# Unrolling every engine loop of a fused AdaLN attention and mixture-of-experts kernel

**Profiler page.** How to read it: one execution, slowest core, us unless ns; L and a number is a source line. 1 busy time by engine, 2 the same in 40 slices (tenths; PEclk the granted TensorE clock), 3 DMA queues, 4 the chain that set the end, 5 groups by cost and what they waited for, 6 DMA issues and landing times.

```text
span 959.5 us, 17480 instructions
## 1 busy us (share of the span) xinstructions
PE 819.3 (85%) x5259; PEld 376.0 (39%) x5260; DVE 642.9 (67%) x1580; ACT 507.3 (53%) x1026; POOL 297.3 (31%) x317
## 2 busy tenths in 40 slices
PE   5887878897899889979997999789977889868996
PEld 2443332233324333343333333333332232338996
DVE  2432987579768977896779677966895587133443
ACT  2114048536763676367636763675365757515663
POOL 2523322503350335033503350335032011033564
PEclk9999999999999999999999999999999999997999
DMA  4205003200430042004200520051005102274441
GB/s 116 81 15 156 25 12 118 68 17 19 140 89 24 12 151 77 22 11 160 68 22 11 168 59 22 11 174 54 22 1 185 37 24 65 56 229 113 127 131 50
DMA packets 64908, 70.61 MB, mean 74 GB/s; under 512 B 8627, under 2 KB 56392, under 8 KB 64864
## 3 DMA queue, kind: packets, MB, share of 16 engines
q1 hardware_dynamic: 60960, 60.85, 21.7%
q0 software_dynamic: 3328, 8.41, 2.4%
q10 hardware_dynamic: 576, 0.79, 0.3%
HBM read 35.96 MB, written 23.84 MB: 62 GB/s over the span
## 4 chain that ended last, share of the span: by engine, by line
PE 36%; issue 25%; DVE 14%; POOL 13%; ACT 8%; DMA 1%; POOLq 1%; SPq 1%; ACTq 0%; DVEq 0%
PE bank L1217 8%; PE bank L1171 6%; PE bank L1201 5%; DVE negmax L1553 5%; PE bank L982 5%; POOL out L774 4%; ACT exps L898 3%; PE bank L1003 3%; POOL rstd L646 2%; PE bank L1034 2%; DVE stats L1355 2%; DVE scores_m L1380 2%; ACT norm L798 2%; PE bank L966 2%; POOL q_blocks L663 1%
## 5 line engine op out<-in xcount | busy, mean ns | idle before, releaser
L898 ACT ACTIVATE exps<-bank 128x512 f32<-128x512 f32 x512 | 292.5, 596 | 241.4 <-PE bank L1201 239.2
L1553 DVE TENSOR_REDUCE negmax<-bank 128x1 f32<-128x512 f32 x512 | 333.6, 683 | 91.1 <-PE bank L1171 90.3
L1171 PE MATMUL bank<-k_packed,q_pairs 128*128 128x512 bf16 x512 | 199.7, 394 | 46.5 <-DVE negmax L1553 44.5
L1201 PE MATMUL bank<-q_pairs,k_packed 128*128 128x512 bf16 x512 | 198.5, 392 | 25.9 <-ACT exps L898 19.3
L646 POOL TENSOR_TENSOR rstd<-vareps,minus_half 128x4 f32<-128x4 f32 x40 | 40.8, 1019 | 432.5 <-DVE vareps L1369 432.5
L1217 PE MATMUL bank<-exps,vones 128*32 128x512 f32 x1024 | 139.9, 618 | 5.3 <-ACT yT L903 5.3
L1171 PEld LDWEIGHTS bank<-k_packed,q_pairs 128*128 128x128 bf16 x512 | 49.3, 97 | 225.1 <-DVE negmax L1553 156.4
L1201 PEld LDWEIGHTS bank<-q_pairs,k_packed 128*128 128x128 bf16 x512 | 50.3, 100 | 129.2 <-ACT exps L898 85.6
L1380 DVE TENSOR_TENSOR scores_m<-bank,table 128x1024 f32<-128x1024 f32 x64 | 78.1, 1224 | 27.9 <-PE bank L982 27.3
L982 PE MATMUL bank<-q_blocks,kT 64*128 64x512 f32 x256 | 71.7, 639 | 6.5 <-DVE scores_m L1380 5.8
L663 POOL TENSOR_TENSOR q_blocks<-qT,table 128x1024 f32<-128x1024 f32 x32 | 59.7, 1896 | 19.9 <-ACT qT L825 19.9
(11 more groups left out here) (167 smaller groups left out, 1061.4 us busy)
## 6 DMA issues: line engine op xcount, KB each, us to landing
k_packed<-packed_rows SPq DMA_DIRECT2D x32, 256.0 KB, 2.8
q_pairs<-packed_rows SPq DMA_DIRECT2D x128, 64.0 KB, 2.5
q_blocks<-slots SPq DMA_DIRECT2D x40, 192.5 KB, 2.4
packed_rows<-parts SPq DMA_DIRECT2D x24, 256.0 KB
packed_rows<-parts SPq DMA_DIRECT2D x8, 384.0 KB
packed_rows<-parts SPq DMA_DIRECT2D x24, 128.0 KB
x<-in_x SPq DMA_DIRECT2D x8, 256.0 KB, 2.9
rows<-modulation SPq DMA_DIRECT2D x8, 256.0 KB, 7.9
```

What stands on the lines that cost most here:

```text
L898: nc.scalar.activation(exps[:, w % EXP_RING, j, :], bank[:, 2 + m % 2, :], ACT.Exp, scale=SCALE).then_inc(exp_ready, 1)
L1171: mm(bank[:, a % 2, :], tile(q_pairs[:, g, j], t), k_part(g, j), start=True, stop=True)\
L1201: mm(bank[:, 2 + m % 2, :], tile(k_part(g, j), t), q_pairs[:, g, j], start=True, stop=True).then_inc(s2_mm, 1)
L1553: V.tensor_reduce(negmax[:, g, j, t:t + 1], bank[:, a % 2, :], AX, ALU.max, negate=True)\
```

**Starting point.**

| what | value |
|---|---|
| time, median of 3 runs | 963.11 us (962.31 to 963.2) |
| profiled execution: its own time, its span | 961.29 us, 959.5 us |
| TensorE busy (matmul) | 819.3 us, 85% |
| VectorE, ScalarE, GpSimd busy | 642.9, 507.3, 297.3 us |
| granted TensorE clock, mean | 0.971 |
| instruction queues q8 and q14 | 24 packets of together 0.39 MB, 20 packets of together 0.16 MB |
| instructions executed, as recorded | 17480 |

**Task.**

```python
def reference(x, ...):                       # x: (8, 512, 128) float32
    sa, ca, ga, sb, cb, gb = modulation(c)   # per batch row
    h = layernorm(x) * (1 + ca) + sa
    x = x + ga * linear_attention(h)         # silu(q), silu(k), rope, causal mask, gate, layernorm, Wo
    h = layernorm(x) * (1 + cb) + sb
    # feed-forward branch, 16 heads of 8, tokens pooled over the batch for the experts
    y = h + softmax_attention(layernorm(h) * w1n + b1n)
    logits = (layernorm(y) * w2n + b2n) @ gate_w + gate_b
    expert = argmax(logits)                  # one of 8 experts for each of 4096 tokens
    z = gelu(xf @ w1[expert]) @ w2[expert]
    return x + gb * (y + z)
```

**Change tried.** Each `Fori` on an engine becomes a Python loop, so the body is emitted once for each iteration; what was computed from the loop's register becomes a constant. Nothing else differs: the order of the work on each engine and the sizes stay.

```diff
@@ sync
-            with sp.Fori(1, B - 2) as i:
+            for i in range(1, B - 2):
                 softmax_row(i, True, True, True)
...
-            with sp.Fori(1, SLOT_TILES // RING) as k:
+            for k in range(1, SLOT_TILES // RING):
                 for r in range(RING):
                     sp.wait_ge(out_stored[r], 16 * k)
                     load_z(k * RING + r, r)
@@ gpsimd
-            with pool.Fori(1, B - 2) as i:
+            for i in range(1, B - 2):
                 roots[:] = [(i - 1) * (LNS + 1) + so_far, 0]
                 softmax_row(i - 1, i + 1, i + 2)
...
-            with pool.Fori(0, SLOT_TILES // RING) as k:
+            for k in range(0, SLOT_TILES // RING):
                 for r in range(RING):
                     scatter_out(k * RING + r, r)
@@ scalar
-            with act.Fori(1, B - 2) as i:
+            for i in range(1, B - 2):
                 softmax_row(i, i + 1, finish(i - 1), values(i), branch(i + 1), inputs(i + 2))
...
-            with act.Fori(0, SLOT_TILES // RING - 1) as k:
+            for k in range(0, SLOT_TILES // RING - 1):
                 for r in range(RING):
                     copy_z(k * RING + r + 1, r + 1)
                     activate(k * RING + r, r)
@@ tensor
-            with pe.Fori(1, B - 2) as i:
+            for i in range(1, B - 2):
                 softmax_row(i, i + 1, True, True, finish(i - 1, True), values(i, True), branch(i + 1),
                             outputs(i, True), inputs(i + 2, i))
...
-            with pe.Fori(1, SLOT_TILES // RING - 1) as k:
+            for k in range(1, SLOT_TILES // RING - 1):
                 for r in range(RING):
                     transpose_z(k, r + 1)
                     up(k * RING + r, r, False)
                     down(k * RING + r - 1, r - 1, False)
@@ vector
-            with dve.Fori(1, B - 2) as i:
+            for i in range(1, B - 2):
                 steps[:] = [(i - 1) * DVE_STEPS + so_far, 0]
                 softmax_row(i, i + 1, finish(i - 1), branch(i + 1), outputs(i), inputs(i + 2))
...
-            with dve.Fori(1, SLOT_TILES // RING - 1) as k:
+            for k in range(1, SLOT_TILES // RING - 1):
                 for r in range(RING):
                     copy_w1(k * RING + r + 2, r, False)
                     gate_y(k, r, False)
```

**Effect.** Faster: a run takes 0.73% less time than it did.

The changed kernel took 954.96 us (median of 6 runs, 952.31 to 956.64); the kernel before took 962.19 us (6 runs, 959.9 to 963.2). The ratio is 0.9927, 95% interval 0.9906 to 0.9949: about 7 us faster. The profiled execution of the changed kernel took 952.31 us with a span of 950.4 us, 9.1 us under the span of before.

A forecast was written before the change was run, and what follows sets the result against it. Order of work and buffer depth were taken to pace attention (TensorE busy 84 of 95.5 us a row), with the experts closer to the sequencers. Attention no change, experts 2.4 us less: 963.1 - 2.4 = 960.7 us, between 953 and 967.

The forecast's parts named there:

- The term of the experts: Expert tiles: looped rounds quicken toward the last round's written-out pace, 2.4 us less, all on the path ending the kernel.
- the right floor: Expert tiles: the last round's four tiles took 7.58 us, 1.895 us a tile, against 2.04 in looped rounds.
- its own 3.5 us: TensorE's looped expert rounds: 24 tiles at 0.15 us less each if they ran at the last round's pace.
- GpSimd has almost no slack: Expert tiles: GpSimd nearly full at 1.9 us a tile, one reason to take about two thirds of 3.5 us.
- TensorE had nothing behind it at the end: Last expert round: this explains part of its faster pace, the other reason to take only 2.4 us.
- I put the attention at no change: Rows of attention: order of work and buffer depth set the pace, so writing out their loops changes nothing.
- the branches over the rows are worth next to nothing: Rows of attention: TensorE's first operation of a new iteration has no idle time before it, so five branches cost almost nothing.
- waits on a register release an engine as early as waits on a constant: Rows of attention: waits inside the loop release their engines as soon as those in written-out rows, so no gain.
- New code costs next to nothing: Instruction fetch in the rows: at most 0.17 us a row, under 1 us for four more rows.
- The way to 968 us: Opposite case: fetching never-repeating code stalls TensorE or VectorE 1 us in each of five rows, experts gain nothing; slower 0.19.

**Why the prediction was right, and where it was off.**

**The main cause.** The kernel became about 7 us faster (962.19 to 954.96 us, ratio 0.9927, 0.9906 to 0.9949), and its largest part is the expert tiles: the last 32 tiles' starts span 60.67 us instead of 64.82. TensorE's pace of 1.895 us a tile is the floor there: in the changed kernel it is busy for all of the 60.67 us. The granted clock in this stretch was 1.00 in every trace, so the clock has no part in it. The loops of ScalarE, VectorE and TensorE each put bubbles, stretches in which TensorE waits, into that pace, mostly at their seams, where one pass of a loop ends and the next begins. ScalarE's loop made the largest: each of its passes began with two loads of the function tables, one before the first copy and one before the first gelu, 1.28 us each. With that loop alone put back the stretch grew by 2.81 us, and with the same loads forced in written-out code by 3.12 us, so it is the loads and not the branch. VectorE's loop alone cost 1.37 us, TensorE's 0.68 us. The bubbles overlap: ScalarE's loop alone costs 2.81 us and the four others together 2.91, but all five cost 4.15. So writing out ScalarE's loop alone brought only 1.24 us of the stretch and no measurable change of the total (0.9997, 0.9978 to 1.0015).

**The direction and the size.** The forecast was 2.4 us less and a time of 960.7 us within 953 to 967; about 7 us went, to 955, inside the range and the likeliest direction. The size was low by a factor of three, in two terms. That the time still lies in the range owes to the range, which reached 7.7 us below the forecast, and not to the sum.

**The term of the experts was mis-sized: 2.4 us forecast, 4.15 us in the traces.** The forecast had the right floor: it read 1.895 us a tile off the last round, and the middle rounds now run at it. It failed where it cut its own 3.5 us (its product, 24 x 0.15, is 3.6) by a third, because "GpSimd has almost no slack" and because TensorE had nothing behind it at the end. Neither held: GpSimd's scatters follow at 15.16 us for 8 tiles, and even then it waits 0.19 us a tile for VectorE; and the 24 tiles of the middle rounds all run at the floor. Summed over their pitches they had 3.9 us above it, the last round 0.3 us, so the uncut 3.5 us would have been near. The forecast also named no cause. It spoke of sequencers, while the trace of before already held eight 1283 ns table loads on ScalarE at the seams of the passes.

**"I put the attention at no change" failed, by little.** The forecast held that the branches over the rows are worth next to nothing, and that waits on a register release an engine as early as waits on a constant. With only the five loops over the rows written out the kernel took 0.9976 of before (0.9963 to 0.999), by that ratio 2.3 us less. The traces agree: five rows, from row 2's to row 7's first multiplication by the sine table on GpSimd, took 475.35 and 475.22 us in the two traces with loops over the rows, and 472.06 to 474.20 us in the six without. The step that failed was to put the branches and registers of all engines at nothing because TensorE had no idle time behind its own branch; the waits and the other engines' branches were not looked at, and no run tells the two apart. At the same granted clock, 0.96, four looped rows of two traces took 95.37 to 95.46 us, and seven of nine written-out rows of six traces 95.13 to 95.24 (the other two 95.37 and 95.67). That is about 0.2 us a row. The rest goes with the clock: nine of the thirty written-out rows ran at 1.00 and took 94.08 to 94.35 us, none of the ten looped rows did (the first of the five in each trace is looped only in part). Why the written-out rows are granted more is open.

**New code costs next to nothing: this held.** The instruction queues moved 0.96 MB instead of 0.55, and between GpSimd's marks no row of the changed kernel took more than 0.14 us longer than the same row before (95.13 against 94.99 us); a smaller cost, hidden in the gain, is not excluded. The way to 968 us, a stall of 1 us a row, did not appear. The Trainium skill, page "Runtime: NRT & Kernel Launch", section "Instruction fetch mechanics", says that a long kernel is streamed in and that crossing a block is mostly hidden; the trace agrees, with 94.65 and 95.14 us for two passes of code that is all new. The same section says that a taken branch to code outside the window that is held at the time stalls the engine. TensorE's first operation after its branch over the rows showed no idle time, while VectorE's seams in the expert loop cost up to 0.48 us (a pitch of 2.38 us); no run here tells whether a fetch or the arithmetic on registers makes that.

**What does not belong to the change.** The two profiled executions differ by 9.1 us. At least 2.6 us of that lie in code without a loop, in two stretches (64 to 90 us and 846 to 857 us of before) where the granted clock was 0.93 and 0.85 before and 1.00 after. The 4.15 us of the experts and the 2.3 us of the rows make 6.4 us of the 7.2 between the medians, inside the interval of 4.9 to 9.0 us; what the loops of GpSimd and SyncE cost the experts was not tried alone.

**What to carry to other kernels.**

Look for table loads at the head of ScalarE's loops, even where the steady order of functions needs none: two loads that the source doesn't show took 1.28 us each on ScalarE in every pass and held TensorE up by 0.94 us a seam, and the written-out expert code had one load in all (a loop body turned so that it starts with the gelu was not tried). Where several engines loop in step, their bubbles at the seams overlap, so removing one loop says little (1.24 us here for a loop that alone costs 2.81). Put them back one at a time into the kernel without any, and read the pitch of the bounding engine, because 3 us in 960 hides in the scatter of totals.

**What was not expected of the hardware.**

A table load showed no drain around it: before, ScalarE's gelu ended at 901.08 us, the load ran from 901.09 for 1.28 us, and the next copy began at 902.39. The Trainium skill, page "ScalarE: Activation LUTs", section "What ACT_TABLE_LOAD costs", gives about 1283 ns for the load, which the trace confirms, and a drain of about 1380 ns for every switch, which this trace does not show. The Trainium skill, page "ScalarE activation tables: per-element evaluation and per-set limits", section "Table sets in the compiler and the runtime", says that loads are placed for each block; that fits two loads in each pass of a loop and one in written-out code. Of the 2.57 us of two loads TensorE lost 0.94 us a seam (2.83 against 1.89 us) when ScalarE's loop alone was put back; the rest cost it nothing.
